# Attention over eight images: the steps of the mixed stages put in another order

### What is the reference?

```python
theta, phi, g = conv1x1(x, theta_w), conv1x1(x, phi_w), conv1x1(x, g_w)   # 64 -> 32 channels, with biases
y  = softmax(theta^T phi) @ g                    # 4096 x 4096 for each image
y1 = softmax(phi^T mb * 32 ** -0.5) @ mb^T       # 4096 x 256
x  = conv1x1(y, W_w) + x + conv1x1(y1, Wz1_w)    # layer 0
adj = softmax(x^T x)                             # 4096 x 4096
x  = adj @ (x^T weight) + x                      # layer 1
```

### What was edited?

In the mixed stages and in the first fill, a tile begins every 3.25 steps, not every four. Each piece of a tile has its own lag in steps: in `fill0` the image's upper half (ScalarE) is made four steps ahead and the lower half (VectorE) two steps ahead, theta is projected one step after the tile's beginning and phi two, ScalarE takes them a step later each, GpSimd makes residues at five, and rows come from eight on. `graph_fill` is laid out in the same way. `full32` has two buffers. The first two tiles of an image are halved before the stage begins. GpSimd's splits go step by step with the residues between them, and in layer 0 of `graph_fill` GpSimd takes all four splits of a tile; before, VectorE took one of them. The upper half of layer 1's values is written by ScalarE from PSUM, not by VectorE. The four steps that closed `graph_fill` stand within its last steps.

```diff
-    POOL_CHUNKS = {"solo": ((0, 2, 3), (0, 2)), "pair": ((0, 2, 3), (0, 2)), "edge": ((0, 2, 3), (0, 2, 3))}
-
-    ROWS0_AT, ROWS1_AT, VALUES0_AT, FILL_TAIL = 6, 2, 6, 6
+    POOL_CHUNKS = {"solo": ((0, 2, 3), (0, 2)), "pair": ((0, 2, 3), (0, 2)), "edge": ((0, 1, 2, 3), (0, 1, 2))}
+
+    FILL_STEPS = 34
+
+    def fill_step(j):
+
+        return 13 * j // 4
+
+    TILE_AT = {fill_step(j): j for j in range(8)}
+    ROW_AT = {}
+    for row in range(32):
+        ROW_AT.setdefault(13 * row // 16, []).append(row)
+    GRAPH_FIRST = {29: 0, 30: 1, 32: 2, 33: 3}
...
-        full32 = sb("full32", [S0, 2, GROUP], F32)
+        full32 = sb("full32", [S0, 4, GROUP], F32)
...
-            def project_image(e, j):
+            def project_image(e, j, i):
 
 
                 n = group_no(e, j)
-                pe.wait_ge(x16_ready, n + 1)
-                pe.wait_ge(phi_ready, n + 1)
-                if j == 0:
-                    pe.wait_ge(acc_free[0], n + 1)
+                if i == 0:
+                    pe.wait_ge(x16_ready, n + 1)
+                    if n > 0:
+                        pe.wait_ge(theta_ready, n)
+                    if j == 0:
+                        pe.wait_ge(acc_free[0], n + 1)
+                else:
+                    pe.wait_ge(phi_ready, n + 1)
...
             def fill0(e, u):
 
-                kt, c = divmod(u, PER)
-                if c == 0 and kt < NK:
-                    project_image(e, kt)
-                if u >= VALUES0_AT and (u - VALUES0_AT) % PER == 0 and u < VALUES0_AT + NC:
-                    project_values(0, e, (u - VALUES0_AT) // PER)
-                if u >= ROWS0_AT:
-                    rows0(e, u - ROWS0_AT)
+                if u - 1 in TILE_AT:
+                    project_image(e, TILE_AT[u - 1], 0)
+                if u - 2 in TILE_AT:
+                    project_image(e, TILE_AT[u - 2], 1)
+                for row in ROW_AT.get(u - 8, ()):
+                    rows0(e, row)
+                if u - 9 in TILE_AT:
+                    project_values(0, e, TILE_AT[u - 9])
...
                 def beside(u):
-                    if u >= ROWS1_AT and u < ROWS1_AT + NC:
-                        rows1(e, u - ROWS1_AT, two_rows)
-                    if u % PER == 3 and u < NC:
-                        project_values(1, e, u // PER)
+                    for row in ROW_AT.get(u - 2, ()):
+                        rows1(e, row, two_rows)
+                    if u - 4 in TILE_AT:
+                        project_values(1, e, TILE_AT[u - 4])
...
             def values32(b, j):
                 n = group_no(b, j)
+                factor = scales1(b)[:, FACTOR1]
                 act.wait_ge(v_psum_ready[1], n + 1)
                 act.wait_ge(v_ready[1], n + 1)
-                act.activation(v32[1][:, :], v1_ps[:, 0:PER * C], ACT.Copy, scale=scales1(b)[:, FACTOR1])\
+                act.activation(v1[:, j * PER:(j + 1) * PER, 0:C],
+                               v1_ps[:, 0:PER * C].rearrange("p (i c) -> p i c", c=C), ACT.Copy, scale=factor)
+                act.activation(v32[1][:, :], v1_ps[:, 0:PER * C], ACT.Copy, scale=factor)\
                     .then_inc(v32_ready[1], 1)
 
             def fill0(e, u):
 
-                kt, c = divmod(u, PER)
-                if kt < NK:
-                    if u == 0:
-                        image_hi(e, 0)
-                    if c == 0 and kt + 1 < NK:
-                        image_hi(e, kt + 1)
-                    if c == 1:
-                        stack_hi(e, kt, 0)
-                    if c == 3:
-                        stack_hi(e, kt, 1)
+                if u + 4 in TILE_AT and TILE_AT[u + 4] > 1:
+                    image_hi(e, TILE_AT[u + 4])
+                if u - 2 in TILE_AT:
+                    stack_hi(e, TILE_AT[u - 2], 0)
+                if u - 3 in TILE_AT:
+                    stack_hi(e, TILE_AT[u - 3], 1)
...
+            def last_by_pool(layer, t):
+
+                return max(n for n in range(t + 1) if n % PER in POOL_CHUNKS["edge"][layer])
+
+            def after_split(layer, b, g, t):
+
+                kt, c = divmod(last_by_pool(layer, t), PER)
+                pool.wait_ge(split_ready[layer][c], group_no(b, g) * NK + kt + 1)
+
             def graph_last(b, e, f):
                 g = NG - 1
                 pool.wait_ge(bank_split_ready[0], group_no(f or B, 0))
                 if b is not None:
                     clear_max_rows(b, g - 1)
                     pool.wait_ge(q1b_cleared, group_no(b, g) + NG)
-                for kt in range(NK):
-                    if b is not None:
-                        for c in POOL_CHUNKS["edge"][1]:
-                            split(b, 1, g, kt, c)
-                        pool.wait_ge(split_ready[1][3], group_no(b, g) * NK + kt + 1)
-                    if f is not None:
-                        stack0_lo(f, kt)
-                        pool.wait_ge(stack0_ready, group_no(f, kt) + 2)
+                    split(b, 1, g, 0, 0)
+                for u in range(FILL_STEPS):
+                    kt, c = divmod(u + 1, PER)
+                    if b is not None and kt < NK and c in POOL_CHUNKS["edge"][1]:
+                        split(b, 1, g, kt, c)
+                    if f is not None and u - 5 in TILE_AT:
+                        if b is not None:
+                            after_split(1, b, g, min(u + 1, NC - 1))
+                        stack0_lo(f, TILE_AT[u - 5])
+                        pool.wait_ge(stack0_ready, group_no(f, TILE_AT[u - 5]) + 2)
...
             def graph_fill(e, f):
-                for kt in range(NK):
-                    if f is not None:
-                        for c in POOL_CHUNKS["edge"][0]:
-                            split(f, 0, 0, kt, c)
-                        pool.wait_ge(split_ready[0][3], group_no(f, 0) * NK + kt + 1)
-                    if kt + 2 < NK:
-                        x1_lo(e, kt + 2)
-                        pool.wait_ge(x1_lo_ready, group_no(e, kt + 2) + 2)
+                if f is not None:
+                    split(f, 0, 0, 0, 0)
+                for u in range(NC):
+                    kt, c = divmod(u + 1, PER)
+                    if f is not None and kt < NK and c in POOL_CHUNKS["edge"][0]:
+                        split(f, 0, 0, kt, c)
+                    if u + 3 in TILE_AT and TILE_AT[u + 3] > 1:
+                        if f is not None:
+                            after_split(0, f, 0, u + 1)
+                        x1_lo(e, TILE_AT[u + 3])
+                        pool.wait_ge(x1_lo_ready, group_no(e, TILE_AT[u + 3]) + 2)
```

More of the change, by code:

```diff
@@ L67, in non_local_then_graph @@
     HEAD = 5
-    assert S0 <= 96 and BC == 2 and PER == 4 and NG == NK and B > 2
-    POOL_CHUNKS = {"solo": ((0, 2, 3), (0, 2)), "pair": ((0, 2, 3), (0, 2)), "edge": ((0, 2, 3), (0, 2, 3))}
-    ROWS0_AT, ROWS1_AT, VALUES0_AT, FILL_TAIL = 6, 2, 6, 6
+    assert NK == 8 and S0 <= 96 and BC == 2 and PER == 4 and NG == NK and B > 2
+    POOL_CHUNKS = {"solo": ((0, 2, 3), (0, 2)), "pair": ((0, 2, 3), (0, 2)), "edge": ((0, 1, 2, 3), (0, 1, 2))}
[7 more added lines that the diff above has]
+    GRAPH_FIRST = {29: 0, 30: 1, 32: 2, 33: 3}
     def group_no(b, g):
@@ L498, in turn_peak @@
                     .then_inc(peak_psum_ready, 1)
-            def project_image(e, j):
+            def project_image(e, j, i):
                 n = group_no(e, j)
-                pe.wait_ge(x16_ready, n + 1)
-                pe.wait_ge(phi_ready, n + 1)
-                if j == 0:
-                    pe.wait_ge(acc_free[0], n + 1)
+                if i == 0:
[6 more added lines that the diff above has]
+                    pe.wait_ge(phi_ready, n + 1)
                 pe.sem_inc(y_seen, 1)
                 cols = bass.ds(j * GROUP, GROUP)
[L510 to L514, removed]
+                ps, (c0, c1), done = ((theta_ps, WCOLS[0], theta_psum_ready),
+                                      (phi_ps, WCOLS[1], phi_psum_ready))[i]
+                pe.matmul(ps[0:S0, :], w16[:, 0, c0:c1], x16[:, cols], start=True, stop=False)
+                pe.matmul(ps[0:S0, :], w16[:, 1, c0:c1], x16[:, cols], start=False, stop=True)\
+                    .then_inc(done, 1)
             def project_values(layer, b, j):
@@ L598, in fill_alone @@
                 turn_peak(e, weights_loaded, WEIGHTS_IN)
-                for u in range(NC + FILL_TAIL):
+                for u in range(FILL_STEPS):
                     fill0(e, u)
@@ L660, in pair_slot @@
                             else:
-                                turn_rows(0, e, s, max_rows_ready[1], n1 + 1)
+                                turn_rows(0, e, s, bank_max_ready, n0 + 2)
                         if (kt, c) == (3, 1):
@@ L718, in beside @@
                             turn_rows(1, b, NG - 1, yt_free[1], group_no(b, NG - 1) + 1)
+                    if u in GRAPH_FIRST:
+                        if f is not None and GRAPH_FIRST[u] == 2:
+                            pe.wait_ge(exp_ready[0], tile0(f, 0, 0) + T[0])
```

(111 more changed lines are left out.)

### What did one profiled run look like?

The page is one execution under the profiler, slowest core; times in us unless marked ns, Lnnn a source line. Parts: engine busy times, 40 slices in busy tenths (PEclk is TensorE's granted clock), DMA queues, the critical chain, the costliest instruction groups (busy, mean ns, idle before and its releaser), DMA issues.

```text
span 5897.7 us, 131490 instructions
## 1 busy us (share of the span) xinstructions
PE 5213.4 (88%) x54536; PEld 3056.0 (52%) x54536; DVE 4619.3 (78%) x7937; ACT 3399.7 (58%) x5121; POOL 3411.6 (58%) x2998
## 2 busy tenths in 40 slices
PE   6877999779997899978999689996899968999899
PEld 2333556445564455644556345563455634556466
DVE  7878888489884888848888488884898848888676
ACT  4564666546665466644666446664466645666455
POOL 4665666556665566655666456664566645666433
PEclk8887999789997799978999789997899978999899
DMA  0000000000000000000000000000000000000000
GB/s 21 8 7 1 8 7 7 5 2 8 7 7 5 4 7 6 7 5 4 9 7 7 2 4 9 7 7 2 4 9 7 7 2 2 3 4 3 3 5 5
DMA packets 17188, 34.26 MB, mean 6 GB/s; under 512 B 3600, under 2 KB 4304, under 8 KB 16592
## 3 DMA queue, kind: packets, MB, share of 16 engines
q1 hardware_dynamic: 16592, 25.85, 1.5%
HBM read 17.45 MB, written 8.39 MB: 4 GB/s over the span
## 4 chain that ended last, share of the span: by engine, by line
PE 62%; DVE 24%; issue 6%; POOL 5%; ACT 3%; SPq 0%; DMA 0%; POOLq 0%; ACTq 0%; DVEq 0%
PE acc_ps L389 16%; DVE max_part L1178 9%; PE row_ps L341 7%; PE row_ps L338 6%; PE row_ps L342 6%; PE col_ps L365 6%; PE col_ps L366 6%; DVE w_rest L1210 5%; PE col_ps L362 5%; POOL w_rest L965 3%; PE acc_ps L393 2%; PE acc_ps L392 2%; DVE max_cols L1200 1%; PE proj_ps L489 1%; DVE neg_max L1183 1%
## 5 line engine op out<-in xcount | busy, mean ns | idle before, releaser
L965 POOL TENSOR_TENSOR w_rest<-w_exp 128x512 f16<-128x512 f32 x2616 | 3013.9, 1165 | 2093.0 <-ACT w_exp L764 2058.4
L764 ACT ACTIVATE w_exp<-col_ps,scales 128x512 f32<-128x512 f32 x4096 | 2814.2, 687 | 2210.7 <-PE col_ps L366 1426.4
L1178 DVE TENSOR_REDUCE max_part<-row_ps 128x1 f32<-128x512 f32 x4096 | 2754.1, 685 | 1010.6 <-PE row_ps L338 506.5
L389 PE MATMUL acc_ps<-v,w_exp 128*128 128x65 f16 (+1 forms) x14336 | 1766.2, 210 | 321.3 <-POOL w_rest L965 251.6
L389 PEld LDWEIGHTS acc_ps<-v,w_exp 128*128 128x128 bf16 x14336 | 1263.1, 100 | 1014.8 <-POOL w_rest L965 363.6
L389 PE MATMUL acc_ps<-v,w_rest 128*128 128x65 f16 (+1 forms) x14336 | 1752.4, 209 | 0.0
L389 PEld LDWEIGHTS acc_ps<-v,w_rest 128*128 128x128 f16 x14336 | 1225.4, 101 | 432.8 <-issue 53.3
L1210 DVE TENSOR_TENSOR w_rest<-w_exp 128x512 f16<-128x512 f32 x1480 | 1217.2, 826 | 74.8 <-ACT w_exp L764 73.4
L338 PE MATMUL row_ps<-k,q 96*128 96x512 f16 x2048 | 860.6, 421 | 117.0 <-DVE max_part L1178 99.1
L341 PE MATMUL row_ps<-k1a,q1a 128*128 128x512 f16 x2048 | 817.3, 399 | 64.2 <-DVE max_part L1178 57.2
L362 PE MATMUL col_ps<-q,k 98*128 98x512 f16 x2048 | 826.8, 404 | 2.8 <-ACT w_exp L764 2.7
(11 more groups left out here) (159 smaller groups left out, 4731.9 us busy)
## 6 DMA issues: line engine op xcount, KB each, us to landing
x_sb<-x_dram SPq DMA_DIRECT2D x128, 128.0 KB, 2.8
out_dram<-out_sb SPq DMA_DIRECT2D x64, 128.0 KB, 2.4
w_stat<-wstat_dram SPq DMA_DIRECT2D x1, 192.0 KB, 2.4
w_proj<-weights_dram SPq DMA_DIRECT2D x1, 144.0 KB, 2.6
bank<-bank_dram SPq DMA_DIRECT2D x1, 128.0 KB, 2.1
g_bias<-g_bias_dram SPq DMA_DIRECT2D x1, 64.0 KB, 2.3
ident<-ident_dram SPq DMA_DIRECT2D x1, 64.0 KB, 2.2
w_out<-out_w_dram SPq DMA_DIRECT2D x1, 32.0 KB, 2.2
```

Source lines behind the costliest of these rows:

```text
L389: mm = pe.matmul(at, part, values, start=False, stop=last, skip_group_check=True)
L764: act.activation(w_exp[layer][:, t % PER, :], col_bank_of(layer, t, two_cols(b, layer, g)), ACT.Exp, scale=by).then_inc(exp_ready[layer], 1)
L965: pool.tensor_tensor(w_rest[layer][:, c, :], w_exp[layer][:, c, :], upper(exp_upper[layer], c, 0, GROUP), ALU.subtract)\
L1178: v.tensor_reduce(max_part[layer][:, i, kt:kt + 1], row_bank_of(layer, i, two), AX_X, ALU.max)\
```

### How long did it take before?

| | |
|---|---|
| median of three | 5900.7 us (5900.55 to 5930.29) |
| profiled execution | 5899.47 us, span 5897.7 us |
| mean granted TensorE clock | 0.917 |
| PE busy | 5213.4 us (88%) |
| DVE busy | 4619.3 us (78%) |
| POOL busy | 3411.6 us (58%) |
| ACT busy | 3399.7 us (58%) |
| chain that ended last | PE 62%, DVE 24%, issue 6%, POOL 5%, ACT 3% |

### What was predicted before the run?

Bounds once the per-tile chain is spread: GpSimd 45.5, ScalarE 44.7, TensorE some 50 us (first stage), VectorE near 60 (second). Gains of 198, 105 and 30 us, 333 in sum, take 5900 to about 5570 us, between 5450 and 5710.

### What happened to the run time?

New time over old: 0.9647, so faster.

The changed kernel takes 5701.3 us (5700.4 to 5701.5), the one before 5900.6 us on the same chip: a ratio of 0.9647, with a 95% interval of 0.9614 to 0.968. That is 199 us less, where 330 were forecast; 5701 lies at the upper end of the range.

The account below looks back on a forecast made before the run.

Parts of the forecast that it names:

- three terms of its sum: Forecast gains: 198 us in the first mixed stages, 105 us in the second ones, an estimated 30 us at the start.
- The first mixed stage: Stage of 102.8 us, held by a chain once per tile; spreading it gives 70 us, 198 us in six periods.
- The clock: First mixed stage: TensorE's 71.4 us at clock 0.68 would be 50 us at the pair slot's 0.98, one bound.
- The second mixed stage: Stage of 85.9 us: VectorE the next limit, floor near 60, 71 us expected; gain 15, seven times, 105 us.
- The four steps that had closed it: End of the second mixed stage: last four steps folded in, counted within its gain of 15 us, seven times.
- The start: First fill and two stages without the third image: same chain, an estimated 30 us more gain.

### Why was the prediction right, and where it fell short?

The prediction was 5570 us, a gain of 330; the kernel went from 5900.6 to 5701.3 us, a gain of 199. It named the direction and the main cause; three terms of its sum were too large, and one was missing.

**The first mixed stage: right.** The claim was that a chain once per tile held it (projection, ScalarE, GpSimd's residue, TensorE behind GpSimd), that spreading it over steps takes that away, and that 103 us become 70. They became 74: 171 us in all stages where 198 were forecast. That this chain is gone is the main cause of the outcome. With the new order in this stage alone the kernel took 0.9708 of the time before; and with GpSimd's residues alone set back from five steps behind the tile's beginning to two, the stage was at 98 us again, GpSimd waited 39.5 us for ScalarE in it, and 144 of the 171 us were lost. Part of what is left is a wait that the prediction didn't name: in the changed stage TensorE waits 13.4 us for VectorE's split of layer 1, where it waited 3.8. The mechanism shows on GpSimd's timeline. Before the change, with the idle time ahead of an instruction and what ended it in brackets:

```profile
1126.70 1.15 POOL L990 TENSOR_TENSOR q<-full,q 32x512 f16<-32x512 f32 x1 [0.35 <-ACT q L843]
1131.56 1.15 POOL L993 TENSOR_TENSOR k<-full,k 32x512 f16<-32x512 f32 x1 [3.72 <-ACT k L843]
1132.79 2.56 POOL L965 TENSOR_TENSOR w_rest<-w_exp 128x512 f16<-128x512 f32 x2
```

And in the changed kernel:

```profile
1131.08 1.15 POOL L1012 TENSOR_TENSOR q<-full,q 32x512 f16<-32x512 f32 x1
1132.28 1.50 POOL L1015 TENSOR_TENSOR k<-full,k 32x512 f16<-32x512 f32 x1
1135.25 1.04 POOL L987 TENSOR_TENSOR w_rest<-w_exp 128x512 f16<-128x512 f32 x1 [1.46 <-ACT w_exp L779]
```

Before, GpSimd stood 3.7 us at the residue of phi with exponentials to be split queued behind it. Now phi is there when it comes.

**The clock: an effect, not a term of its own.** The sum took TensorE at the clock of the pair slots as one bound, and the granted clock did rise with the work, from between 0.69 and 0.73 to between 0.88 and 0.93. The Trainium skill says in "TensorE: Matmul & The Clock Gate", section "What's actually happening", that the slower of two levels is the default, and that activity releases it. The trace with matmuls added to the second stage agrees: its clock rose from between 0.73 and 0.76 to between 0.82 and 0.89. What the clock is worth in the first stage was not run by itself; the same steps took 76.8 us at 0.85 and 74.0 at 0.93 in a kernel that differs by a second row bank in the other mixed stage alone, so over that stretch it is some 3 us.

**The second mixed stage: this step failed.** The prediction read VectorE's busy time as the next limit: 70.6 us, less the splits given to GpSimd and the cast given to ScalarE, a floor near 60 and 71 us expected, 105 us of gain in all. VectorE's work did fall to 62.9 us, and TensorE's wait for GpSimd's subtractions ahead of its matmuls fell from 11.4 us to 0.9, but the stage stayed at 84.7 where 71 were expected. In its place stood an alternation that the prediction hadn't looked for: in this stage a layer has one PSUM bank for its row tiles, so TensorE can't write the next one until VectorE has taken the maxima of the last, and VectorE can't begin until it is written. The chain of the changed kernel (start, us, what):

```profile
1185.45 0.70 DVE max_part L1216
1186.15 0.05 issue
1186.19 0.39 PE row_ps L351
1186.59 0.23 PE row_ps L352
1186.82 0.02 issue
1186.84 0.70 DVE max_part L1216
1187.54 0.05 issue
1187.59 0.39 PE row_ps L351
```

A row tile of layer 1 takes 1.4 us in this way, where VectorE alone needs 0.7. With a second bank for layer 1 the stage, counted with the 10 us of passage ahead of it, fell from 94.5 to 87.6 us in the mean, without any work taken away; with matmuls added to hold the clock up (0.82 to 0.89) it fell by 1.5 us, and with 4.1 us less VectorE work by 2.3. So the alternation is shown as the largest of the three that were tried. Part of its 6.9 us came with a higher clock: at 0.72 the stage with two banks still took 91.6 us, against 95.0 with one bank at 0.73. Layer 0's bank wasn't doubled, and how far the stage would then fall is open, as is what a full clock would give. The Trainium skill has a rule for the bank too ("PSUM — Partial Sum Buffer", section "Summary: rules for kernel authors"): to read PSUM while a matmul runs, aim the matmul at a different bank, or at least a different quadrant. The 6.9 us agree with it.

**What the second stage did give stands outside it.** The four steps that had closed it were folded into its last steps, as the prediction said, and the pair slot behind it began earlier and at a higher clock (0.90 to 0.94 before, 1.00 after): that slot fell from between 85 and 88 us to 74.0, 91 us in all. In a kernel with only the second stage in the new order it was 74.0 too. Stage and slot together gave 85 us where 105 were forecast. None of it shows as a shorter stage; that the fold is what shortened the slot is argued from its place, as no run leaves the fold out alone.

**The start: wrong.** An estimated 30 us were to come from the first fill and from the two stages at the start that lack the third image. They took 7 us more, 3 of them in the groups of layer 0 between the fill and these stages. The first fill, from its first halving to the first exponential behind it, went from 47.0 to 49.4 us, with VectorE busy for 38.1 and 39.1 of them; the first mixed stage without layer 1 beside it, from the copy of the accumulators to the next exponential, went from 51.4 to 55.0, with VectorE busy for 42.1 and 42.8. So VectorE was busy for some four fifths of both, before and after, and the chain per tile left little to gain; which wait set their pace isn't shown. A chain seen in one stage was carried to stages with another limit, without reading their rows.

**The other pair slots: not in the sum at all.** They took 51 us more. Six of them end just ahead of a first mixed stage and did change: ScalarE now halves the first two tiles of the next image there, which it did in the stage before. These six took 26 us more, 73.3 us each where it had been 69. At the clock that such a slot had before, 0.98, it took 70.6 us in the kernel with the first stage alone in the new order, so some 10 us of the 26 are work moved out of the first stages, and come off their 171. The other 16 us, and 25 in the 36 slots whose steps are as before, are lost in the clock near a slot's end. Three whole slots of the changed kernel in turn, and the last 12 to 16 us of the first two:

```profile
1476.40:1551.90 75.50, 73.07 (x833) 45.05 (x832) 67.72 (x114) 48.23 (x73) 48.11 (x42) 1.00 0.02 7
1551.90:1630.70 78.80, 76.53 (x835) 46.49 (x833) 68.10 (x114) 48.35 (x74) 47.93 (x42) 0.96 0.02 7
1630.70:1708.50 77.80, 75.00 (x830) 46.10 (x829) 65.47 (x110) 48.31 (x74) 48.09 (x42) 0.96 0.02 7
```

```profile
1540.00:1551.90 11.90, 10.70 (x133) 6.24 (x130) 9.78 (x19) 8.24 (x13) 6.82 (x6) 1.00 0.00 1
...
1615.00:1630.70 15.70, 14.66 (x139) 8.10 (x138) 10.66 (x20) 8.54 (x15) 6.90 (x6) 0.78 0.00 1
```

The first two slots run the same steps; one keeps full clock through its end and takes 75.5 us, the other falls to half for part of it and takes 78.8. Which slot is struck differs from image to image and kernel to kernel: these 42 slots summed to 3127 us before the change, 3178 after, and between 3142 and 3186 in the six other kernels, in one execution of each. Whether the change itself causes the fall isn't shown; why the clock falls at one slot's end and not at the next is open.

The shortfall is so accounted for: 27 us in the first stage, 20 in the second with its slot, 37 at the start and 51 in the other pair slots make 135, which is what lies between forecast and gain in the profiled executions (a sum of 333 less 198).

### What carries over to other kernels?

Where engines follow written orders, look for the instruction that waits in the middle of an engine's list with ready work behind it, and move it later by as many steps as its producer needs: here one lag on GpSimd, put back alone, cost 144 of 171 us. Before a busy time is taken as a stage's next floor, see how many buffers stand between the two engines; with one bank a row tile took 1.4 us here, TensorE's time and VectorE's in turn, where VectorE alone needs 0.7. And a gain read in one stage is carried to another only after that stage's own rows are read.

### What did the runs show of the hardware?

In the second mixed stage the granted clock moves between its two levels, and adding matmuls nobody reads raised it (from 0.73 to 0.76 up to 0.82 to 0.89) without making the stage longer in the mean of six. With all four splits of a tile on GpSimd, VectorE's subtraction of the values' lower half in the second stage, unchanged in shape, took 665 ns in the mean in place of 425; GpSimd's own subtractions took 1059 ns in place of 1217. The Trainium skill has a possible reason for the first in "SBUF — State Buffer", section "SBUF: two separate sides": VectorE with two operands in SBUF and a GpSimd instruction that reads SBUF share a port pair, and one waits for the other's whole instruction. No run here isolates this cause.
